# A token-shift feed-forward layer: scaling, squaring and normalising on ScalarE, its operands in two buffers

## The diff under test

The layer's mix is written as mu * xn plus (1 - mu) * shifted xn: ScalarE writes the scaled xn (four activations of 128x512 for a group), VectorE adds the shifted part in four operations, and GpSimd's `diff` is gone. xr and xk lie in two buffers each, used in turn, in the space of weights that are no longer needed. ScalarE squares (`kact`) and, in phase 3, writes xn in `ln` stage 2 from a scale and a bias that VectorE makes. For the last attention group the output norm is done in four activations of ScalarE and two VectorE operations (128x1024 each) in place of GpSimd's eight. The stage lists of phase 3 are put in another order.

```diff
@@ -164,7 +164,7 @@
             before = {}
-            ahead = {0: [("ln", 0), ("ln", 1)], 1: [("ln", 2)], 2: turn, 3: [("diff",), ("ln", 0, 1), ("ln", 1, 1)],
+            ahead = {0: [("ln", 0), ("ln", 1)], 1: [("ln", 2)], 2: turn, 3: [("ln", 0, 1), ("ln", 1, 1)],
                      5: [("mix",), ("ln", 2, 1)]}
@@ -236,19 +236,18 @@
     if phase == 3:
-        more = part != "last"
-        ln = [("ln", 0), ("ln", 1), ("ln", 2)]
+        ln = [("ln", k) for k in range(3)]
         tail = [("tail", k, 0) for k in range(8)]
-        affine = [("affine", k, half, 0) for k in range(4) for half in range(2)]
+        k, r, vv = ([(name, 0), (name, 1)] for name in ("k", "r", "vv"))
+        k += [("kact",)]
         if part == "first":
-            return (tail[0:2] + [("k", 0), ("k", 1)] + turned(3) + tail[2:3] + [("diff",)] + affine
-                    + [("r", 0), ("r", 1), ("kact",), ("mix",)] + ln + [("vv", 0), ("vv", 1)])
+            return (k + tail[0:2] + turned(3) + r + [("mix",)] + tail[2:3] + [("norm",)] + ln[0:2] + vv + ln[2:3] + tail[3:4])
         if part == "second":
-            return ([("k", 0), ("k", 1)] + turned(3) + [("diff",)] + tail[3:8] + [("r", 0), ("r", 1), ("kact",), ("mix",)]
-                    + [("vv", 0), ("vv", 1), ("oqt", 0), ("woq", 0, 0), ("woq", 1, 0)] + ln)
-        return ([("ln", 0), ("ln", 1)] * more + [("k", 0), ("k", 1)] + turned(3) * more + [("diff",)] * more
-                + [("r", 0), ("r", 1), ("kact",)] + [("ln", 2)] * more + [("mix",)] * more + [("vv", 0), ("vv", 1)])
+            return (k + tail[4:5] + turned(3) + tail[5:7] + r + [("mix",)] + tail[7:8] + [("oqt", 0)] + vv + [("woq", 0, 0), ("woq", 1, 0)] + ln)
+        if part == "loop":
+            return k + r + turned(3) + vv[0:1] + [("mix",)] + vv[1:2] + ln
+        return k + r + vv
@@ -521,9 +520,8 @@
         we3_parts = [v.rearrange("p (k e f) -> p k e f", k=KT, e=E3) for v in (we3_hi, we3_lo)]
-        xr = work_q[:, 0:KT * GT].rearrange("p (k n) -> p k n", k=KT)
-        xk = work_q[:, 1024:1024 + KT * GT].rearrange("p (k n) -> p k n", k=KT)
-        diff = work_v[:, 2048:2048 + KT * GT].rearrange("p (k n) -> p k n", k=KT)
+        xr, xk = ([w_attn[:, (2 + 2 * parity_ + j) * 1024:(3 + 2 * parity_ + j) * 1024].rearrange("p (k n) -> p k n", k=KT)
+                   for parity_ in range(2)] for j in range(2))
         krelu = work_k[:, 0:KT * GT].rearrange("p (k n) -> p k n", k=KT)
@@ -573,6 +571,8 @@
         csm = sb("csm", [P, 4, 4])
+        one_less = csm[:, 0:2, 0:KT]
+        shift, shift_t = csm[:, 2, :], csm[:, 3, :]
         mx = sb("mx", [P, GB])
@@ -631,7 +631,7 @@
         coef_ready = sem("coef_ready")
-        diff_ready = sem("diff_ready")
+        mix_scaled, shift_ready, tail_normed = sem("mix_scaled"), sem("shift_ready"), sem("tail_normed")
         qs_ready = sem("qs_ready")
@@ -663,6 +663,10 @@
             return ((ATT[st.phase] - 1) * NG + st.i + n) * GB + b
+        def side_of(st, n):
+            return ({"first": 0, "second": 1, "loop": 0, "last": 1}[st.part] + n) % 2
@@ -881,12 +885,6 @@
                         pool.tensor_tensor(low_, rest, mid, ALU.subtract).then_inc(cm_ready, 1)
-                    elif stage == "diff":
-                        v = lambda z: z[:, :, :].rearrange("p k (b n) -> p (k b) n", b=GB)
-                        pool.wait_ge(a_done, st.a("xt", 1, 1) + 1)
-                        pool.tensor_tensor(v(diff)[:, :, 1:P], v(xnT)[:, :, 1:P], v(xnT)[:, :, 0:P - 1], ALU.subtract
-                                           ).then_inc(diff_ready, 1)
                     elif stage == "exs":
@@ -1268,7 +1266,7 @@
                             pe.wait_ge(mix_ready, st.i + 1)
-                        product(bank[:, :], [(late3["wk1"][:, kt, f * P:(f + 1) * P], xk[:, kt, :]) for kt in range(KT)]
+                        product(bank[:, :], [(late3["wk1"][:, kt, f * P:(f + 1) * P], xk[side_of(st, 0)][:, kt, :]) for kt in range(KT)]
                                 ).then_inc(a_full, st.a_inc(*key))
@@ -1276,7 +1274,7 @@
                             n = (2 * half + b) * P
-                            mm = product(bank[:, b * D:(b + 1) * D], [(xr[:, kt, n:n + P], late3["wr1"][:, kt, :])
+                            mm = product(bank[:, b * D:(b + 1) * D], [(xr[side_of(st, 0)][:, kt, n:n + P], late3["wr1"][:, kt, :])
                                                                      for kt in range(KT)])
@@ -1478,6 +1476,32 @@
                         ins = act.activation(krelu[:, at[0], :], bank[:, :], ACT.Relu)
+                    elif stage == "kact":
+                        act.wait_ge(a_done, st.a("k", 1) + 1)
+                        act.activation(kact[:, :, :], krelu[:, :, :], ACT.Square).then_inc(kact_ready, 1)
+                    elif stage == "mix":
+                        act.wait_ge(a_done, st.a("xt", 1, 1) + 1)
+                        for kt in range(KT):
+                            for j, z in ((1, xk), (0, xr)):
+                                ins = act.activation(z[side_of(st, 1)][:, kt, :], xnT[:, kt, :], ACT.Copy,
+                                                     scale=cols[:, j, kt:kt + 1])
+                            ins.then_inc(mix_scaled, 1)
+                    elif stage == "norm":
+                        act.wait_ge(tail_rstd, NG)
+                        for b in range(GB):
+                            ins = act.activation(o_norm[:, b, :], o_tok[:, b, :], ACT.Identity,
+                                                 scale=rstdt[:, b:b + 1], bias=shift_t[:, b:b + 1])
+                        ins.then_inc(tail_normed, 1)
+                    elif (stage, *at) == ("ln", 2) and ph == 3:
+                        act.wait_ge(shift_ready, st.i + 1)
+                        for b in range(GB):
+                            ins = act.activation(xn[:, b, :], x[:, st.normed, b, :], ACT.Identity,
+                                                 scale=rstd[:, b:b + 1], bias=shift[:, b:b + 1])
+                        ins.then_inc(xn_ready, 1)
                     elif stage == "r":
@@ -1624,6 +1648,7 @@
                 if (ph, st.part) == (2, "begin"):
+                    ts(one_less, cols[:, 0:2, :], -1.0, 1.0, ALU.mult, ALU.add)
                     dve.tensor_copy(pick[:, :, :], pickf[:, :].unsqueeze(2).to_broadcast([P, 4, P])
@@ -1644,7 +1669,8 @@
                             dve.drain()
+                            if ph == 3:
+                                dve.wait_ge(xn_ready, st.normalised() - 1)
@@ -1655,17 +1681,19 @@
                         else:
-                            if ph in (3, 5, 7):
+                            if ph in (5, 7):
...
                                 refined(st, ("ln", 1, *at[1:]), rstd, nv[:, :], na_[:, :])
-                            for b in range(GB):
+                            if ph == 3:
+                                stt(shift, mv[:, :, 0], -1.0, rstd, ALU.mult, ALU.mult).then_inc(shift_ready, 1)
+                            for b in range(0 if ph == 3 else GB):
                                 ins = ts(xn[:, b, :], x[:, group, b, :], mv[:, b, 0:1], rstd[:, b:b + 1],
...
                                 dve.drain()
-                            else:
+                            elif ph != 3:
                                 ins.then_inc(xn_ready, 1)
@@ -1915,10 +1943,20 @@
                             refined(st, ("tail", 1, n), *(z[:, both(st), :] for z in (rstds, nvs, nas)))
+                            if ph == 3:
+                                stt(shift_t, mvt[:, :, 0], -1.0, rstdt, ALU.mult, ALU.mult)
                             dve.drain().then_inc(tail_rstd, 1)
...
-                            dve.wait_ge(tail_affine, 2 * (st.tailed(n) + 1))
+                            if ph == 3:
+                                row = lambda j: rows[:, j].unsqueeze(1).to_broadcast([P, GB, D])
+                                dve.wait_ge(tail_normed, 1)
+                                tt(o_norm, o_norm, row(0), ALU.mult)
+                                dve.drain()
+                                tt(o_norm, o_norm, row(1), ALU.add)
+                                dve.drain()
+                            else:
+                                dve.wait_ge(tail_affine, 2 * (st.tailed(n) + 1))
                             mean_square(qst, o_norm)
@@ -1941,24 +1979,13 @@
-                        dve.wait_ge(diff_ready, st.next + 1)
-                        if ph == 2:
-                            dve.wait_ge(t_full, pair(st, PAIRS - 1, 0) + 1)
-                        if ph == 3:
-                            dve.wait_ge(a_full, st.a("r", 1) + 1)
                         v = lambda z, kt: z[:, kt, :].rearrange("p (b n) -> p b n", b=GB)
                         for kt in range(KT):
-                            xs, ds_ = v(xnT, kt), v(diff, kt)
-                            for j, z in ((0, xr), (1, xk)):
-                                m = cols[:, j, kt:kt + 1]
```

(9 more changed lines are left out.)

## What the kernel has to compute

```python
# end of phase 2, "tail": o is the attention's output
o = (o - mean(o)) * rsqrt(var(o) + 1e-5) * ln_gamma + ln_beta
x = x + tanh(g_xattn[1]) * bit_linear(o, wo)        # RMS norm, 8-bit rounding, product
# phase 3
xn = (x - mean(x)) / sqrt(var(x) + 1e-5)
x_prev = xn shifted by one token, zero at token 0
xr = mu_r * xn + (1 - mu_r) * x_prev
xk = mu_k * xn + (1 - mu_k) * x_prev
k_act = square(relu(xk @ W_k.T))
x = x + tanh(g_ffn[1]) * sigmoid(xr @ W_r.T) * (k_act @ W_v.T)
```

## Where the time went without the edit

| | |
|---|---|
| median of three runs | 1559.54 us (1555.98 to 1559.91) |
| profiled execution | 1560.19 us |
| span of its profile | 1558.4 us |
| TensorE matmul busy | 1349.4 us, 87% |
| VectorE busy | 956.0 us, 61% |
| ScalarE busy | 625.9 us, 40% |
| GpSimd busy | 555.3 us, 36% |
| mean granted TensorE clock | 0.911 of full speed |

### One profiled run, no edit

One profiled execution on the slowest core, in us unless ns is written; L12 is line 12 of the kernel. 1 busy time (PEld: TensorE's weight loads), 2 busy tenths in 40 slices (PEclk: granted clock), 3 DMA queues, 4 the chain that ended last, 5 costly groups with the idle time before them and its releaser, 6 DMA issues.

```text
span 1558.4 us, 31281 instructions
## 1 busy us (share of the span) xinstructions
PE 1349.4 (87%) x11522; PEld 1128.0 (72%) x11522; DVE 956.0 (61%) x2173; ACT 625.9 (40%) x1167; POOL 555.3 (36%) x609
## 2 busy tenths in 40 slices
PE   6899999999778988889787766589998889987997
PEld 4677787877667877778666554468887677766997
DVE  5764828376577666676558776756664455543674
ACT  3161624336344343434455442125552265542222
POOL 0260525327574454555625442411110031110233
PEclk9899999999989999999978776899997999995998
DMA  5100000020100000000230000000000000000000
GB/s 196 55 1 1 15 0 13 1 88 1 68 15 0 15 1 1 14 1 1 50 122 2 1 0 1 1 1 16 24 17 1 0 15 15 13 1 1 14 13 28
DMA packets 15684, 32.04 MB, mean 21 GB/s; under 512 B 4184, under 2 KB 11104, under 8 KB 14304
## 3 DMA queue, kind: packets, MB, share of 16 engines
q1 hardware_dynamic: 15584, 30.73, 5.6%
HBM read 28.62 MB, written 2.10 MB: 20 GB/s over the span
## 4 chain that ended last, share of the span: by engine, by line
issue 26%; PE 18%; DVE 10%; POOLq 6%; POOL 4%; DVEq 3%; ACT 3%; ACTq 0%
PE s_pair L941 4%; PE d_bank L941 3%; PE a_bank L941 3%; PE t_pair L941 3%; POOLq L797 2%; POOLq L899 2%; DVE work_k L1841 1%; PE s_pair L1094 1%; DVE xn L1664 1%; PE t_pair L1102 1%; POOL rstds L790 1%; DVE work_q L1573 1%; POOLq L878 1%; DVE x L1849 1%; PE a_bank L1149 1%
## 5 line engine op out<-in xcount | busy, mean ns | idle before, releaser
L1738 DVE TENSOR_REDUCE cmxs<-s_pair 128x8 f32<-128x1024 f32 x96 | 117.2, 1221 | 67.3 <-PE s_pair L1094 65.6
L1102 PE MATMUL t_pair<-work_q,work_k 32*128 32x128 f32 x1536 | 154.5, 320 | 0.0
L1094 PE MATMUL s_pair<-work_k,work_q 32*128 32x256 f32 x768 | 117.3, 426 | 36.1 <-DVE cmxs L1738 19.8
L1102 PEld LDWEIGHTS t_pair<-work_q,work_k 32*128 32x128 f32 x1536 | 129.4, 207 | 2.4
L811 POOL TENSOR_TENSOR work_k_r<-work_k,work_k_r 128x512 fp32r<-128x512 f32 x56 | 77.0, 1375 | 149.0 <-ACT work_k_r L1476 149.0
L790 POOL TENSOR_TENSOR rstds<-nv,minus_half 128x4 f32<-128x4 f32 x31 | 32.3, 1041 | 256.5 <-DVE nv L1650 256.4
L1094 PEld LDWEIGHTS s_pair<-work_k,work_q 32*128 32x128 f32 x768 | 76.0, 202 | 51.9 <-issue 36.0
L840 POOL TENSOR_TENSOR prob<-prob,rden 128x512 f32<-128x512 f32 x64 | 66.5, 1039 | 99.4 <-DVE rden L1755 98.8
L1476 ACT ACTIVATE work_k_r<-work_k 128x512 fp32r<-128x512 f32 x56 | 35.4, 632 | 142.5 <-DVE work_k L1841 142.5
L1099 PE MATMUL t_pair<-c_hi 12*128 12x128 bf16 x768 | 89.7, 230 | 1.8 <-ACT c_hi L1400 1.6
L1841 DVE TENSOR_TENSOR work_k<-d_bank,work_q 128x512 f32<-128x512 f32 x49 | 33.8, 689 | 88.8 <-PE d_bank L941 56.2
(11 more groups left out here) (548 smaller groups left out, 4353.9 us busy)
## 6 DMA issues: line engine op xcount, KB each, us to landing
ctxT<-in_ctxT SPq DMA_DIRECT2D x12, 512.0 KB, 3.4
w_ffn<-in_w SPq DMA_DIRECT2D x3, 1024.0 KB, 6.9
w_ffn<-in_w SPq DMA_DIRECT2D x1, 2304.0 KB, 8.3
work_v<-in_ctx SPq DMA_DIRECT2D x4, 512.0 KB, 3.9
w_ffn<-in_we SPq DMA_DIRECT2D x1, 2048.0 KB
out<-x SPq DMA_DIRECT2D x4, 512.0 KB, 3.0
x<-in_x SPq DMA_DIRECT2D x1, 1536.0 KB, 19.8
w_ffn<-in_w SPq DMA_DIRECT2D x1, 1536.0 KB, 6.7
```

What stands on the lines that cost most here:

```text
L1094: mm_s = pe.matmul(s_pair[:, e, f * 256:(f + 1) * 256].rearrange("p (e k) -> p e k", e=2), qT[strip(r), f, seq], kTm[strip(r), f, :, seq], ...
L1102: mm_t = pe.matmul(t_pair[:, e, m * P:(m + 1) * P], kTm[strip(r), f, m % 2, seq_t], qT[strip(r), f, seq_t], start=False, stop=True)
L1738: dve.tensor_reduce(cmxs[:, j // 2 % 2, 2 * (j % 2):2 * (j % 2) + 2, :], s_pair[:, :, :].rearrange("p e (m k) -> p e m k", m=4), AX.X, ALU.max
```

## A guess before measuring

Phase 3 was taken as bound by a chain from TensorE to VectorE and back; 2.7 us by the loop's k plus about 4.3 us to the last k made about 7 us, giving 1552.5 us, range 1546.5 to 1558.0.

## Measured

The kernel now needs 0.56% more time.

The changed kernel takes 1562.89 us (median of 17 runs, 1558.28 to 1569.13); the kernel before, run beside it, takes 1552.73 us (17 runs, 1547.79 to 1559.91). The ratio is 1.0056, 95% interval 1.0040 to 1.0073: slower by 8.7 us on 1552.73, with an interval of 6.2 to 11.3 us. The profiled execution of the changed kernel took 1558.77 us, near the lowest of its runs, while that of before took 1560.19 us, above the highest of those in the comparison. So the two spans (1556.6 and 1558.4 us) say little beside each other; a stretch that holds the same work in both can. I take the one from the oqt copy of the third attention group to the first transposes of phase 4.

What follows compares the result with a forecast made beforehand.

Steps and rivals of the forecast that it cites:

- The first k would start about 1.1 us later, as VectorE waits for ScalarE's scaling: End of phase 2: ScalarE scales only after the oqt copy, VectorE waits, so the first k starts about 1.1 us later.
- The second k would come 1.5 us earlier: First step of phase 3: shorter mix without GpSimd puts second k at 981.8 instead of 983.27, 1.5 us gained, loss included.
- The loop's k would come 2.7 us earlier: Second step of phase 3: despite a loaded VectorE, the loop's k starts at about 1009 instead of 1011.69.
- From there to the last k would take 14 us instead of 18.3, by the second buffers: Loop's k to last k: r stops waiting for xn, mix for r; 18.3 us becomes 14, about 4.3 gained.
- The last step would keep its length: Last step of phase 3: its length stays as before the change.
- The way to end slower, at about 1565 us: a longer VectorE chain holds xn and oqt back, and products run at the low clock: Phase 3: longer VectorE chain delays xn, oqt; three or four low-clock sets, 1.7 us each: about 1565 us; slower 0.07.

## Review

### Why the prediction was wrong

The forecast was a gain of about 7 us, from 1559.54 to 1552.5 us (range 1546.5 to 1558.0); measured were 1562.89 us beside 1552.73 us, a loss of 8.7 us. The stretch below is the one from the oqt copy of the third attention group (ScalarE copies its rounded output for the next product) to the first transposes of phase 4, and holds all that was changed but two small operations.

**The main cause.** The change gave ScalarE the writing of xn, and listed it at the end of a step. An engine works through its list in order, so ScalarE stood before xn of a coming group, waiting for VectorE's bias (24.7 us in three waits), while the k product of the next step lay finished: in the last step the product was over at about 1030.7 us and its relu began at 1034.62, so vv came 2.6 us late and ran at a mean granted clock of 0.72, between its levels of 1.2 and 2.4 GHz, 5.11 us instead of 3.62. With nothing changed but ScalarE's own order, xn behind the square, that wait fell to 3.0 us and the stretch from 89.58 to 82.32 us (83.63 before the change), and the kernel went from 1.0056 of the time before to 0.9947 (0.9923 to 0.9971). With xn back on VectorE the stretch fell to 82.83 us and the ratio to 1.0020 (0.9992 to 1.0049). The Trainium skill, PSUM — Partial Sum Buffer, section Engine vs sequencer instructions, states the rule behind it: ScalarE's queue is strict FIFO. The trace agrees: no relu starts ahead of the xn that stands before it (in the last step xn at 1032.64 us, relu at 1034.62).

**Shown and not shown.** Of the 8.7 us (6.2 to 11.3), 5.95 lie in the stretch, by one profile of each kernel, and are caused by the order: undoing it alone takes away 7.26 us, and what is left of the change makes the stretch 1.31 us shorter than before. The rest, 0.3 to 5.4 us by the interval, lies outside, where the work is the same but for two small operations and the profiles differ by the granted clock; it was not located. Nor is all of the fall in the ratio from 1.0056 to 0.9947 shown to be the order's: it is some 17 us, and 7.26 of them lie in the stretch. The runs with xn behind the square had a mean granted clock of 0.922, those of the changed kernel 0.914; whether the order brings that about was not tried.

**Step by step.**

- *The first k would start about 1.1 us later, as VectorE waits for ScalarE's scaling.* Right: 1.31 us.
- *The second k would come 1.5 us earlier.* It came 0.27 us earlier. The mechanism held (VectorE's mix took 2.72 us instead of 7, TensorE's wait ahead of that k fell from 3.84 to 1.43 us), but two terms were too small: the first k product took 6.14 us (mean granted clock 0.60) where it had taken 5.31 before (0.69, so even that was not all at the low level of 1.2 GHz), and the four scaled copies took 2.55 us where two pairs of plain copies, 2.16 us, were counted. The Trainium skill, ScalarE: Activation LUTs, section What ACT_TABLE_LOAD costs, gives 186 ns + 0.833 ns an element for an activation with immediate scale and bias, and about 93 ns more for a scale or bias that is a pointer. An estimate from it for 512 elements and one such operand is 706 ns; the trace agrees, with a mean of 711 ns against 595 for the plain copy, which reads PSUM.
- *The loop's k would come 2.7 us earlier.* It came 1.09 us later, 3.8 us off. The prediction said that oqt waits for the tail and yet counted a gain. In the list the rounding that oqt needs stands behind VectorE's mix, and that mix waits 3.03 us for ScalarE; TensorE stood idle for 7.00 us ahead of oqt. With the rounding ahead of the mix (and ScalarE's order mended) that idle time fell to 1.09 us and the loop's k came 7.4 us earlier than with the order mended alone.
- *From there to the last k would take 14 us instead of 18.3, by the second buffers.* It took 18.89 us, with 4.9 us the largest miss in the sum. With ScalarE's order mended it took 15.99 us, 2.3 us less than before the change: there is a gain, though what the buffers alone give was not tried, and the late relu took it and more. The 14 us were still 2 us too few.
- *The last step would keep its length.* This is the step that failed outright. It took 15.66 us instead of 11.41, because ScalarE's xn for the next phase stands ahead of the step's own relu. With the order mended it took 11.40 us. The sum followed TensorE's and VectorE's lists and never asked what stands ahead of the relu in ScalarE's.
- *The way to end slower, at about 1565 us: a longer VectorE chain holds xn and oqt back, and products run at the low clock.* The time was near (1562.89 us) by luck: 1565 was counted up from 1559.54 us, a loss of 5.5 us where 8.7 were measured. In part it happened: oqt was held, and vv took 5.38 us in the loop step and 5.11 in the last instead of 3.62. But the late xn was not what cost the time. With ScalarE's order mended xn of the loop step was written just as late (61.55 us from the start of the stretch, against 61.65), and vv took 3.62 us in both steps.

### What to carry to other kernels

When work moves to an engine with idle time, follow that engine's own list: an instruction that waits for another engine holds everything listed behind it, also work that is ready and that a third engine waits for. An engine whose busy share is low (42% here) can hold up the critical path in this way; put what waits long behind what is ready early. Judge a local change by a stretch of the trace with the same work in it, and the whole time by many runs of both kernels side by side.

### What the runs showed of the hardware that I had not expected

Ahead of the changed part the same work, but for two small operations, took 952.2 to 957.8 us in five profiles, with a mean granted clock of 0.93 in the shortest and 0.91 in the longest, and the work behind it 510.9 to 519.1 us. A gain of 8.1 us in the stretch (75.54 against 83.63) showed as 4.4 us in the time (ratio 0.9972, interval 0.9952 to 0.9991), and a gain of 1.3 us (82.32) as 8.3 us (0.9947, interval 0.9923 to 0.9971). The kernel before alone spread from 1547.78 us in a run at a mean granted clock of 0.926 to 1564.21 us in one at 0.911.
